# Row maxima of two attention layers: two heads at a time in two 64-row halves of the matmul array

### Which function is being tuned?

```python
attn = einsum('bhqd,bhkd->bhqk', q, k) / sqrt(8)      # 16 heads, 1024 x 1024, dk = 8
attn = softmax(attn + causal, axis=-1)                # layer 1, causal
scores = einsum('bhqk,bhkd->bhqd', attn, v)
...
attn = softmax(scores / sqrt(8), axis=-1)             # layer 2, all keys
o = einsum('bhqk,bhkd->bhqd', attn, v)
```

### What was edited?

The maxima get operands of their own, QM and KM, of 64 rows a head (eight products instead of nine) and with two heads one above the other on 128 partitions. A unit is now two heads by 512 keys at most: two 64-row matmuls into the two banks of a slot, the causal mask added by two more matmuls over the whole array, and one reduction for both heads. The maxima of the two key halves are joined by a minimum of the negated values. QM and KM are double-buffered and loaded ahead of the stacks, by twelve DMAs a group, from `k_scratch` and a new scratch `qm_scratch`.

```diff
+MAX_TERMS = ((0, 0), (0, 1), (0, 2), (1, 0), (1, 1), (1, 2), (2, 0), (2, 1))
+MAX_IN = 16 * 12
...
 def max_units(causal):
-    return [(j, qt, P * (qt + 1) if causal else T) for half in range(2) for j in range(HG)
-            for qt in range(half * NT // 2, (half + 1) * NT // 2)]
+    out = []
+    for half in range(2):
+        for pair in range(HG // 2):
+            for qt in range(half * NT // 2, (half + 1) * NT // 2):
+                for c in range(half + 1 if causal else 2):
+                    out.append((half, pair, qt, c, min(HALF, P * (qt + 1) - c * HALF) if causal else HALF))
+    return out
...
-        side[2, 11] = side.get((2, 11), []) + [("out", "k"), ("load", 0)]
-        side[3, 3] = [("vg", 0), ("vg", 1), ("vg", 2), ("load", 1)]
+        side[2, 11] = side.get((2, 11), []) + [("out", "k"), ("mload", 0), ("load", 0)]
+        side[3, 3] = [("vg", 0), ("vg", 1), ("vg", 2), ("mload", 1), ("load", 1)]
...
+    items += [("merge", 1, g), ("split", 1, g, ("max", g, len(units) - 1, causal), causal)]
...
+        QM = sb("QM", [P, 2, HG // 2, T], BF16, att)
+        KM = sb("KM", [P, 2, HG // 2, T], BF16, att)
...
+                    def load_max(g):
+                        if a and g != 2:
+                            wait_slot_full(sp, [it for it in order if it[:2] == ("max", (g + 2) % G)][-1])
+                        for e in range(2):
+                            heads = slice(HG * g + 2 * e, HG * g + 2 * e + 2)
+                            qv = qm_d.rearrange("j (d h) t -> j d h t", d=D)[:, :, heads].rearrange("j d h t -> j d (h t)")
+                            kv = k_d.rearrange("j (d h) t -> (j d) h t", d=D)[:, heads].rearrange("r h t -> r (h t)")
+                            n = 0
+                            for part in range(NPART):
+                                terms = sum(q == part for q, _ in MAX_TERMS)
+                                lo = 64 * e + n * D
+                                sp.dma_start(KM[lo:lo + terms * D, g % 2].rearrange("r i t -> r (i t)"),
+                                             kv[0:terms * D]).then_inc(max_in[g], 16)
+                                sp.dma_start(QM[lo:lo + terms * D, g % 2].rearrange("r i t -> r (i t)"),
+                                             qv[part].unsqueeze(0).to_broadcast([terms, D, 2 * T])).then_inc(max_in[g], 16)
+                                n += terms
...
+                                        sp.dma_start(qm_d.rearrange("j p t -> p j t"), parts[:]).then_inc(parts_out, 16)
...
                     def do_max(it):
-                        j, qt, keys = units(it)
...
-                        if g in (0, G - 1):
-                            pe.wait_ge(stack_in[g], STACK_IN)
+                        if g != 1:
+                            pe.wait_ge(max_in[g], MAX_IN)
                         wait_slot_free(pe, it)
-                        w = QS[g][0:MROW, qt // 4, j, qt % 4 * P:(qt % 4 + 1) * P]
-                        at = qt * P if causal else T
-                        if causal:
-                            nc.tensor.matmul(slot(it)[:, at:at + P], w, KS[g][0:MROW, j, at:at + P],
-                                             start=True, stop=False)
-                            last = nc.tensor.matmul(slot(it)[:, at:at + P], idb[:], mask_q, start=False, stop=True)
-                        for c in range(0, min(at, keys), HALF):
-                            e = min(c + HALF, at)
-                            last = nc.tensor.matmul(slot(it)[:, c:e], w, KS[g][0:MROW, j, c:e], start=True, stop=True)
+                        diag = causal and c == qt // 4
+                        for e in range(2):
+                            rows_of = slice(64 * e, 64 * e + 64)
+                            last = nc.tensor.matmul(slot(it)[:, e * HALF:e * HALF + keys],
+                                                    QM[rows_of, g % 2, pair, qt * P:(qt + 1) * P],
+                                                    KM[rows_of, g % 2, pair, c * HALF:c * HALF + keys],
+                                                    start=True, stop=True)
+                        if diag:
+                            for e in range(2):
+                                at = e * HALF + keys - P
+                                last = nc.tensor.matmul(slot(it)[:, at:at + P], idb[:], mask_q, start=False, stop=True,
+                                                        skip_group_check=True)
...
-                            emptied(nc.vector.tensor_reduce(NM[:, half, at:at + 1], slot(it)[:, 0:keys], AX.X,
-                                                            ALU.max, negate=True), it)
+                            top_of = NM[:, half, c].rearrange("p (j t) -> p j t", t=4)
+                            emptied(nc.vector.tensor_reduce(top_of[:, pair::2, qt % 4],
+                                                            slot(it)[:].rearrange("p (e k) -> p e k", e=2)[:, :, 0:keys],
+                                                            AX.X, ALU.max, negate=True), it)
+                        elif it[0] == "merge":
+                            half, g = it[1:]
+                            last = next(x for x in splits if x[1:3] == (half, g))[3]
+                            wait_slot_emptied(dve, last)
+                            nc.vector.tensor_tensor(NM[:, half, 0], NM[:, half, 0], NM[:, half, 1], ALU.min)\
+                                .then_inc(merged, 1)
```

More of the change, by code:

```diff
@@ L40 @@
 STACK = NPART * NPART * D
+MAX_TERMS = ((0, 0), (0, 1), (0, 2), (1, 0), (1, 1), (1, 2), (2, 0), (2, 1))
+MAX_IN = 16 * 12
 MROW = 96
 KROWS = MROW + NPART
-Q_OUT = 16 * NPART * 2
+Q_OUT = 16 * (NPART * 2 + 1)
 SLOTS = 40
@@ L135, in plan @@
         if prep:
-            items = PROLOGUE + [("load", 0)] + [it for it in items if it[0] == "vg"] + [("load", 1), ("load", 2)]
+            items = (PROLOGUE + [("mload", 0), ("load", 0)] + [it for it in items if it[0] == "vg"]
+                     + [("mload", 1), ("load", 1), ("load", 2)])
         if prep:
@@ L141, in plan @@
     side[0, 0] = [("vg", G - 1)] + side.get((0, 0), [])
-    side[0, 2] = side.get((0, 2), []) + [("load", G - 1)]
+    side[0, 2] = side.get((0, 2), []) + [("mload", 2), ("load", G - 1)]
+    side[1, 2] = [("mload", 3)] + side.get((1, 2), [])
     for g in range(G):
@@ L158, in plan @@
             units = max_items((g + 1) % G, causal_next)
-            cost = np.cumsum([0.0] + [keys + 100 for _, _, keys in max_units(causal_next)])
+            cost = np.cumsum([0.0] + [2 * keys + 100 for *_, keys in max_units(causal_next)])
             busy = np.array([sum(VECTOR_COST.get(x, VECTOR_COST.get(x[0], 0)) for x in items) for items in todo])
@@ L180, in max_items @@
     items = []
-    for u in range(HG * NT):
+    units = max_units(causal)
+    n_first = sum(half == 0 for half, *_ in units)
+    for u, (half, *_) in enumerate(units):
         items.append(("max", g, u, causal))
-        if u % 16 == 15:
-            items.append(("split", u // 16, g, items[-1]))
-        if u == 19:
+        if u == n_first:
+            if not causal:
+                items.append(("merge", 0, g))
+            items.append(("split", 0, g, ("max", g, n_first - 1, causal), causal))
+        if u == n_first + 3:
             items.append(("turn", 0, g))
+    items += [("merge", 1, g), ("split", 1, g, ("max", g, len(units) - 1, causal), causal)]
     return items
@@ L197, in build_kernel @@
     q_d = scratch("q_scratch", [NPART, D, G, 2 * HG * HALF], BF16)
+    qm_d = scratch("qm_scratch", [NPART, P, T], BF16)
     k_d = scratch("k_scratch", [NPART, P, T], BF16)
@@ L273, in build_kernel @@
         stack_in = [isem(f"stack_in{g}") for g in range(G)]
+        max_in = [isem(f"max_in{g}") for g in range(G)]
+        merged = isem("merged")
         heads_in = [isem(f"heads_in{n}") for n in range(2)]
@@ L309, in build_kernel @@
         mask_q, mask_k = MASKS[:, 0], MASKS[:, 1]
-        NM = sb("NM", [P, 2, 16], F32, att)
+        QM = sb("QM", [P, 2, HG // 2, T], BF16, att)
+        KM = sb("KM", [P, 2, HG // 2, T], BF16, att)
+        NM = sb("NM", [P, 2, 2, 16], F32, att)
         NMR = sb("NMR", [P, 2, 16], F32, att)
@@ L356, in iteration @@
             splits = [it for _, items in ticks for it in items if it[0] == "split"]
+            merges = [it for _, items in ticks for it in items if it[0] == "merge"]
             turns = [it for it in order if it[0] == "turn"]
@@ L429, in load_stack @@
                         ends[stack_in[g]] = STACK_IN
+                    def load_max(g):
[14 more added lines that the diff above has]
+                                n += terms
+                        ends[max_in[g]] = MAX_IN
                     def heads_out(g):
@@ L459, in _ @@
                                 ends[rows_in[half]] = ends.get(rows_in[half], 0) + 16
+                            elif it[0] == "mload":
+                                if it[1] < 2:
+                                    sp.wait_ge(parts_out, Q_OUT + 16)
```

(25 more changed lines are left out.)

### What does the profiler show before the change?

How to read it: one execution, slowest core, us unless ns; L and a number is a source line. 1 busy time by engine, 2 the same in 40 slices (tenths; PEclk the granted TensorE clock), 3 DMA queues, 4 the chain that set the end, 5 groups by cost and what they waited for, 6 DMA issues and landing times. The chain is left out here.

```text
span 1996.2 us, 28066 instructions
## 1 busy us (share of the span) xinstructions
PE 1571.0 (79%) x10220; PEld 686.2 (34%) x10220; DVE 1216.1 (61%) x1973; ACT 985.7 (49%) x2143; POOL 382.9 (19%) x581
## 2 busy tenths in 40 slices
PE   2499777976896698869987699887999889941598
PEld 1144333433443343322222232222322232211598
DVE  3466555644664475857765578666777678512365
ACT  0055443543454355546765366654676566730243
POOL 3002103200320022011100131002210020004466
PEclk8599888978998798979998799988999899975799
DMA  4110120113011201211123100121011200017531
GB/s 132 72 47 28 70 99 33 44 67 97 22 51 73 83 33 67 94 56 62 74 80 125 57 33 28 70 81 40 33 43 70 82 33 12 12 56 241 181 90 52
DMA packets 66722, 135.73 MB, mean 68 GB/s; under 512 B 9786, under 2 KB 44861, under 8 KB 61645
## 3 DMA queue, kind: packets, MB, share of 16 engines
q1 hardware_dynamic: 63264, 125.55, 18.4%
q0 software_dynamic: 3328, 8.41, 1.2%
HBM read 85.95 MB, written 55.61 MB: 71 GB/s over the span
## 5 line engine op out<-in xcount | busy, mean ns | idle before, releaser
L753 DVE TENSOR_REDUCE NM<-slot 128x1 f32<-128x1024 f32 (+7 forms) x1024 | 976.1, 986 | 444.8 <-PE slot L545 333.9
L714 ACT ACTIVATE PT<-stb 128x512 f32<-128x512 f32 (+3 forms) x1792 | 879.5, 554 | 728.4 <-PE stb L638 456.6
L545 PE MATMUL slot<-KALL,QALL 96*128 96x512 bf16 (+3 forms) x1664 | 503.7, 372 | 50.5 <-DMA QALL<-q_scratch 24.1
L607 PE MATMUL OB<-PT,VG 128*32 128x512 f32 (+3 forms) x3584 | 450.8, 576 | 4.9 <-ACT PT L714 4.2
L638 PE MATMUL stb<-QALL,KALL 99*128 99x512 bf16 x1280 | 407.7, 393 | 24.9 <-PEq L289 12.1
L638 PEld LDWEIGHTS stb<-QALL,KALL 99*128 99x128 bf16 x1280 | 109.3, 99 | 347.8 <-ACT PT L714 243.2
L545 PEld LDWEIGHTS slot<-KALL,QALL 96*128 96x128 bf16 x1664 | 151.2, 102 | 205.9 <-DVE NM L753 62.6
L540 PE MATMUL slot<-KALL,QALL 96*128 96x128 bf16 x512 | 120.0, 235 | 108.9 <-DMA QALL<-q_scratch 36.7
L853 POOL TENSOR_SCALAR NMP<-NM 128x16 bf16<-128x16 f32 x64 | 13.2, 206 | 803.7 <-DVE NM L753 729.4
L632 PE MATMUL stb<-QALL,KALL 99*128 99x128 bf16 x512 | 111.6, 230 | 29.3 <-PEq L289 18.9
L540 PEld LDWEIGHTS slot<-KALL,QALL 96*128 96x128 bf16 x512 | 51.8, 101 | 216.3 <-issue 117.1
(11 more groups left out here) (116 smaller groups left out, 1133.1 us busy)
## 6 DMA issues: line engine op xcount, KB each, us to landing
KALL<-k_scratch SPq DMA_DIRECT2D x32, 576.0 KB
QALL<-q_scratch SPq DMA_DIRECT2D x96, 192.0 KB
heads_scratch<-OT SPq DMA_DIRECT2D x32, 512.0 KB, 3.7
sorted_scratch<-in_no_token SPq DMA_DIRECT2D x8, 962.5 KB
XS<-sorted_scratch SPq DMA_DIRECT2D x40, 192.5 KB, 2.4
q_scratch<-parts SPq DMA_DIRECT2D x48, 128.0 KB, 2.1
k_scratch<-parts SPq DMA_DIRECT2D x7, 768.0 KB, 3.6
NUM<-heads_scratch SPq DMA_DIRECT2D x8, 512.0 KB, 4.8
```

The costliest lines, as they stand in the source:

```text
L545: last = nc.tensor.matmul(slot(it)[:, c:e], w, KS[g][0:MROW, j, c:e], start=True, stop=True)
L607: last = nc.tensor.matmul(OB[32 * j:32 * j + 32, off:HALF], VG[g][:, kt, j, :], PT[:, n % 2, j, off:HALF], start=(kt == 0), stop=(kt == la ...
L714: nc.scalar.activation(PT[:, n % 2, j, off:HALF], stb[:, m % 3, off:HALF], ACT.Exp, scale=SCALE).then_inc(exp_done, 1)
L753: emptied(nc.vector.tensor_reduce(NM[:, half, at:at + 1], slot(it)[:, 0:keys], AX.X, ALU.max, negate=True), it)
```

### What were the times without the change?

| | |
|---|---|
| time, median of 3 runs | 2002.54 us (2001.13 to 2006.38) |
| span of the profiled execution | 1996.2 us |
| PE busy | 1571.0 us (79%) |
| PE weight loads busy | 686.2 us (34%) |
| VectorE busy | 1216.1 us (61%) |
| ScalarE busy | 985.7 us (49%) |
| GpSimd busy | 382.9 us (19%) |

### What was expected?

TensorE, busy 79% of the span, was taken to bound the attention stages. The sum was 2002 - 40 (loads) + 10 (array), near 1972 us, with a range of 1885 to 2035 us.

### What happened to the run time?

Run time went up by 7.8%.

The changed kernel takes 2158.0 us (median of 4 runs, 2146.2 to 2166.5) where the kernel before takes 2002.0 us: a ratio of 1.0778 (95% interval 1.0749 to 1.0807), 156 us slower. The profiled execution after has a span of 2163.6 us, 167 us longer than the one before.

A forecast was written before the change was run, and what follows sets the result against it.

The forecast's parts named there:

- the gain lies in the loads: Before a batch's first maxima: they wait for their own 1 MB instead of the stacks, saving about 40 us over six batches.
- 10 us worse: TensorE in all: a unit entering and leaving the 64-row shape costs 0.48 us against 0.44, causal masks full-width again.
- the charge for the second weight load: In each 64-row unit on TensorE: about 0.1 us of the forecast 0.48 us.
- The rival for slower: Each array switch drains 0.15 us or more; roughly 900 units cost TensorE 90 us more, ending near 2040 us; slower 0.32.

### Why was the prediction wrong?

The forecast was 1972 us, 2002 less 40 for the loads and plus 10 for the array, with 0.60 on faster; the kernel takes 2158 us.

**The main cause.** The loss comes from the new loads, not from the array. With the new store and the loads alone added to the old kernel, its matmuls untouched, it took 2199.5 us, 198 us more; with everything of the change but the transfers (constant operands), it took 1946.3 us, 56 us less. What grew on TensorE were waits: the kernel's busy time fell by 45 us, and over 200 us of waiting came in. The loads repeat each query part over a leading dimension of three or two, as the stacks had done all along over three, and while stacks alone were loading the DMA share was 0.18 to 0.19, which is the share of three engines of sixteen, at about 80 GB/s. The change puts another 1 MB for each group of heads (about half of it, the queries, in this form) on top of 1.2 MB that already went that way. Without the repeating dimension, the same bytes in nearly twice as many DMAs, the new query loads took the kernel from 2158 to 2054 us; with the stacks done so too it was 1904 us, and the DMA share while loading 0.78. That a repeating dimension is held to as many engines as it has copies is inferred from the shares and from these two runs; no view shows the engines one by one.

The Trainium skill, in "DMA: Bandwidth & Descriptors", section "Rules for kernel authors", says that a leading zero-stride broadcast of c copies confines the DMA to at most c engines. The share of 0.19 with a broadcast of three agrees; without one it was 0.78.

**The step that failed: "the gain lies in the loads".** It counted only the loads before the first maxima of a batch, and there it had the sign right: that wait fell from 60.8 to 31.8 us on TensorE, 29 us where 40 were forecast. It left out that the loads for all groups go through the same queue in front of three things that TensorE waits for in every iteration. The transposed maxima and the end of the iteration come behind them: the first score matmuls of iterations waited 188 us in place of 49, and the rows of the transposed maxima another 20 us. The reciprocals for the output projection come behind them as well: that wait went from 78 to 178 us. In each iteration their store was issued 3.7 us later, behind a longer row of issues, and took 9.0 us longer from there until they could be loaded. The forecast had the DMA share of 0.19 before it, and read it only as a reason why the new loads would land sooner, not as a limit that nearly twice the bytes would run into.

**The step on the array, "10 us worse", was off by its sign.** A unit was put at 0.48 us against 0.44, by charging the second weight load and both changes of shape. In the trace of the changed kernel a unit costs 0.32 us and about 0.1 us before it, and a step of the full layer with two units takes 2.72 us. In the kernel before it took 2.83 us:

```profile
1292.21 1.06 PE L607 MATMUL OB<-PT,VG 128*32 128x512 f32 x8
...
1295.04 1.06 PE L607 MATMUL OB<-PT,VG 128*32 128x512 f32 x8
```

Over 256 steps that is 28 us, and the same kernel with both matmuls over 128 rows took 1975.9 us against 1946.3, 29.6 us more. So the halves do run together: per step the two units are 0.24 us shorter, their way out included, the two entries into their shape cost 0.2 us, and the 0.08 us by which the 32-column tiles started late behind full matmuls is gone behind a 64-row pair. The forecast had charged a unit 0.08 us on the way in, 0.1 us for the second weight load, 0.22 us for the pair and 0.08 us on the way out. The trace shows 0.1 us on the way in and 0.32 us for the rest, 0.42 us in all: the charge for the second weight load on top of both changes was too much, and the late start that goes away was left out.

The rest of the 56 us lies mostly in the causal layer: its four iterations took 721 us with the halves and 722 without, against 737 in the kernel before (from 99 to 837 us of its span, so that layer ends there and not at about 950 us, and the full layer at about 1770 us). There the units gain and the halves do not; what it is in the units (24 in place of 32 a group, fewer weight loads) was not taken apart.

The Trainium skill, in "TensorEngine Tiling (Array Packing)", section "Tiling Modes", says that a change of tiling mode drains the engine. The 0.1 us before a 64-row pair agree with a cost of that kind; on the way out it is not seen by itself, and would be part of the 0.32 us.

**The rival for slower, 2040 us by drains of the array, was on the right side for the wrong reason.** The kernel with the 64-row shape and no added transfers gained 56 us. The rival's own terms, 90 us of drains less 40 us for the loads, add up to 2052 us and not 2040.

**What spreading did not cure, and what stays open.** Even with all loads spread, the change brought nothing: the old kernel with only its stacks spread took 1894.8 us (ratio 0.9445, 0.9415 to 0.9475), the changed one 1903.6 us (0.9504, 0.9473 to 0.9535). The waits for reciprocals and at iteration starts are 70 us longer there, more than the 46 us of busy time that it saves. For the reciprocals, 51 us of the 70, the queue shows why: their store stands behind a row of 34 load issues that takes 12.0 us where the 12 of the old kernel take 4.2, and goes out 6.4 us later in each of seven iterations. So the added loads cost twice, by the time of their transfers and by their row of issues, and spreading ends only the first. That the change would win its 56 us with those loads in another queue, or behind the urgent transfers, is not shown; neither was tried.

### What carries over to other kernels?

Before adding loads to a queue, list what stands behind them in that queue and is waited for by a busy engine, small transfers and ends of iterations above all, and charge the new transfers to each, their issues as well as their bytes. The DMA share that sat at 0.18 to 0.19 here, 3/16, while a transfer was awaited was a saturated path, not an idle one: give the access pattern an outer dimension with many rows instead of a repetition, which here was worth 109 us to the old kernel by itself. A gain of compute on the bottleneck engine counts only when the transfers that feed it are part of the sum.

### What did the runs show of the hardware that was not expected?

Two 64-row matmuls of 512 columns in the two halves of the array, into two banks, took 0.32 us from the first start to the next full matmul, against 0.44 us for two full ones, with the way back to the full shape inside the 0.32 us. Issuing a DMA with the repeating dimension took about 0.7 us of SyncE's queue, an eight-row one about 0.33 us (three in 0.98 us), and rows of 16 issues in the first form and of 34 in the second took 10.1 and 12.0 us on average. Three issues that take 2.1 us in the first set of loads of an iteration, and 3.6 to 7.2 us at the same place in the iterations of the kernel before, held the queue for 14.04 us, and everything behind them with it; that the engines in use were backed up is how I read it.
